# Last norm split over ScalarE and VectorE in eight banks, row transfers of two rows a partition, scatters on one wait

**Profile.** One profiled execution on the slowest core, in us unless ns is written; L12 is line 12 of the kernel. 1 busy time (PEld: TensorE's weight loads), 2 busy tenths in 40 slices (PEclk: granted clock), 3 DMA queues, 4 the chain that ended last, 5 costly groups with the idle time before them and its releaser, 6 DMA issues.

```text
span 563.8 us, 13587 instructions
## 1 busy us (share of the span) xinstructions
PE 453.5 (80%) x4006; PEld 361.2 (64%) x4006; DVE 385.9 (68%) x1330; ACT 315.8 (56%) x1134; POOL 214.8 (38%) x266
## 2 busy tenths in 40 slices
PE   6969856799999999999999874566138999992880
PEld 3445424688787878787877753342138999992880
DVE  3466646588989898999989756663726887781370
ACT  0216557599898989898978631110117777740140
POOL 6025540011313131313133426776702666665182
PEclk9979988799999999999999977665559999998895
DMA  8402999989899999999994003232543444432721
GB/s 285 103 2 77 214 198 153 112 83 114 91 110 94 106 97 102 92 109 91 123 101 124 2 29 111 85 102 89 149 104 80 141 126 139 140 94 90 282 85 71
DMA packets 92701, 63.45 MB, mean 113 GB/s; under 512 B 59640, under 2 KB 87854, under 8 KB 92462
## 3 DMA queue, kind: packets, MB, share of 16 engines
q1 hardware_dynamic: 87092, 52.66, 61.3%
q0 software_dynamic: 5568, 10.30, 5.4%
HBM read 37.51 MB, written 20.79 MB: 103 GB/s over the span
## 4 chain that ended last, share of the span: by engine, by line
PE 52%; DVE 12%; DMA 9%; issue 9%; POOL 8%; SPq 7%; ACT 2%; POOLq 0%; DVEq 0%; ACTq 0%
SPq L372 7%; PE bank L827 7%; PE bank L816 6%; DMA area_a<-qk_parts 6%; PE bank L742 3%; PE bank L509 3%; PE bank L619 3%; POOL area_b L1442 3%; DVE area_d L1170 2%; PE bank L701 2%; PE bank L663 2%; PE bank L668 2%; PE bank L679 2%; POOL x_slots L1502 1%; PE bank L704 1%
## 5 line engine op out<-in xcount | busy, mean ns | idle before, releaser
L909 ACT ACTIVATE area_d<-bank,neg_max 128x177 f32<-128x177 f32 x288 | 116.9, 417 | 30.7 <-DVE neg_max L1153 29.4
L1170 DVE SCALAR_TENSOR_TENSOR area_d<-area_d,rsum,late 128x177 f32<-128x177 f32 x288 | 105.0, 419 | 0.1
L1477 POOL TENSOR_TENSOR rsum_rep<-rsum,one 128x256 f32<-128x256 f32 x48 | 29.4, 612 | 185.6 <-DVE rsum L1179 182.5
L1515 POOL DMA_INDIRECT y_tokens<-area_c,dest_i x60 | 57.5, 959 | 51.8 <-DVE area_c L1376 34.3
L909 ACT ACTIVATION_READ_ACCUMULATOR area_d<-bank,neg_max 128x1 f32 x288 | 61.0, 212 | 0.0
L1502 POOL DMA_INDIRECT x_slots<-x,row_i x46 | 46.3, 1007 | 20.8 <-issue 12.4
L916 ACT ACTIVATE area_d<-bank 128x369 f32<-128x369 f32 x96 | 45.8, 477 | 3.5 <-PE bank L686 2.9
L1158 DVE TENSOR_REDUCE neg_max<-bank 128x2 f32<-128x354 f32 x96 | 47.6, 496 | 0.0
L1153 DVE TENSOR_REDUCE neg_max<-bank 128x1 f32<-128x177 f32 x96 | 32.4, 337 | 19.3 <-PE bank L663 18.8
L827 PE MATMUL bank<-w_up,area_c 128*128 x240 | 43.9, 327 | 0.3 <-ACT area_c L992 0.3
L816 PE MATMUL bank<-x_hi,slot_w 128*128 128x256 f32 x180 | 42.3, 311 | 0.3 <-DVE x_lo L1364 0.3
(11 more groups left out here) (191 smaller groups left out, 1251.2 us busy)
## 6 DMA issues: line engine op xcount, KB each, us to landing
area_a<-qk_parts SPq DMA_DIRECT2D x128, 72.0 KB, 5.1
area_a<-qk_parts SPq DMA_DIRECT2D x128, 66.4 KB, 5.5
qk_parts<-area_b SPq DMA_DIRECT2D x18, 354.0 KB, 4.9
x_rows<-x_slots SPq DMA_DIRECT2D x30, 193.0 KB, 2.5
area_c<-y_tokens SPq DMA_DIRECT2D x8, 384.0 KB, 5.8
area_a<-in_x_patch SPq DMA_DIRECT2D x6, 392.0 KB, 4.9
hn_b<-area_h SPq DMA_DIRECT2D x16, 144.0 KB, 2.6
x<-x SPq DMA_DIRECT2D x5, 384.0 KB, 3.0
```

The lines of the kernel that those rows point to most:

```text
L909: ins = fn(e1[k % 2][:, w, :], src[w], ACT.Exp, bias=neg_max[k % 2][:, w:w + 1], accum_out=sum1[k % 2][:, w:w + 1])
L1170: ins = v.scalar_tensor_tensor(out=att[k % 2][:, at:at + N], in0=e1[k % 2][:, w, :], scalar=rsum1[k % 2][:, w:w + 1], in1=mask[:], op0=ALU ...
L1515: pool.indirect_dma_start(out=y_dram[:, :], out_offset=bass.IndirectOffsetOnAxis(ap=dest_i[:, i, h:h + 1], axis=0), in_=y_slot[i % YBUF][: ...
```

**Starting point.**

| | before |
|---|---|
| runs, median (lowest to highest) | 565.43 us (564.04 to 567.51) |
| profiled execution, its own time | 565.67 us |
| its span in the trace | 563.8 us |
| PE, PEld busy | 453.5 us (80%), 361.2 us (64%) |
| DVE, ACT, POOL busy | 385.9 us (68%), 315.8 us (56%), 214.8 us (38%) |
| chain that ended last | PE 52%, DVE 12%, DMA 9%, issue 9%, POOL 8%, SPq 7%, ACT 2% |

**Computes.**

```python
def _layer_norm(t, gamma, beta):
    mu = jnp.mean(t, axis=-1, keepdims=True)
    var = jnp.mean(jnp.square(t - mu), axis=-1, keepdims=True)
    return (t - mu) * jax.lax.rsqrt(var + LN_EPS) * gamma + beta

logits = _gelu(x @ w1 + b1) @ w2 + b2
routing = jax.nn.softmax(logits, axis=-1)
topv, topi = jax.lax.top_k(routing, 2)
sparse = ...                       # the two gates of a token, made to sum to 1
z = _gelu(jnp.einsum('bsh,ehd->bsed', x, down_w) + down_b)
expert_out = jnp.einsum('bsed,edh->bseh', z, up_w)
moe_out = jnp.einsum('bseh,bse->bsh', expert_out, sparse)
return _layer_norm(x + moe_out, gamma, beta)        # inside: h = h + this
```

**Patch.** The zero fills and the tile loads put rows 2p and 2p+1 of a tile on partition p, as one piece of 1,544 bytes, in place of rows p and 128+p; `place` follows. The loaded tile is now contiguous, so ScalarE's copy of columns 128 to 191 goes to a buffer of its own, written twice. The scatter of results no longer waits for `dest_done` beside `slot_out`. In the last norm the sums go through four pairs of banks; GpSimd's work there is gone. ScalarE takes the square root and applies scale and shift from PSUM; VectorE takes the reciprocal and the shift, multiplies by gamma and adds the residual.

```diff
-    load(x_dram[row, :].rearrange("(s p) c -> p s c", p=128),
-         fill[:].unsqueeze(1).to_broadcast([128, HALF, XW]), x_filled)
+    load(x_dram[row, :].rearrange("(p s) c -> p (s c)", p=128), fill, x_filled)
...
-    rows = x_dram[bass.ds(row, SLOT), :].rearrange("(s p) c -> p s c", p=128)
-    load(x_rows[i % XBUF][:, :, 0:XW], rows, x_in[i % XBUF])
+    rows = x_dram[bass.ds(row, SLOT), :].rearrange("(p s) c -> p (s c)", p=128)
+    load(x_rows[i % XBUF][:].rearrange("p s c -> p (s c)"), rows, x_in[i % XBUF])
...
 def widen(i):
-    x = x_rows[i % XBUF]
+    x = x_rows[i % XBUF][:, :, 1 + F0:XW].unsqueeze(2).to_broadcast([128, HALF, 2, F1])
     act.wait_ge(x_in[i % XBUF], 16 * (i // XBUF) + 16)
-    fn(x[:, :, XW:XR], x[:, :, 1 + F0:XW], ACT.Copy).then_inc(widened, 1)
+    fn(twice[i % 2][:], x, ACT.Copy).then_inc(widened, 1)
...
 # TensorE, last part
-    if n >= 2:
-        pe.wait_ge(summed, n - 1)
+    if n >= 4:
+        pe.wait_ge(scaled, n - 3)
     for t in tiles_of(n):
         s = t % QSUB
-        o = bank[token_bank(n) + s // 2][...]      # 2 * (n % 2)
+        o = bank[sum_bank(n) + s // 2][...]        # 2 * (n % 4)
...
 # ScalarE, last part
+fn(sum_k[:, 0:1], eps, ACT.Sqrt)
 for n in range(NQ):
-    act.wait_ge(rstdy_done, n + 1)
-    act.wait_ge(summed, n + 1)
-    for s in range(len(tiles_of(n))):
-        y = y_raw[n % 2][:, s, :]
-        ins = fn(y, y, ACT.Copy, scale=rstd_y[n % 2][:, s:s + 1])
+    act.wait_ge(mv_done, n + 1)
+    fn(std_y[n % 2][:, 0:subs], mv[n % 2][:, 0:subs, 1], ACT.Sqrt, bias=eps).then_inc(std_done, 1)
+    act.wait_ge(shift_done, n + 1)
+    for s in range(subs):
+        ins = fn(y_raw[n % 2][:, s, :], bank[sum_bank(n) + s // 2][...], ACT.Identity,
+                 scale=rstd_y[n % 2][:, s:s + 1], bias=shift_y[n % 2][:, s:s + 1])
     ins.then_inc(scaled, 1)
...
 # VectorE, last part: the four (y - mean) * gamma of a group are gone
+def finish(n):
+    dve.wait_ge(scaled, n + 1)
+    v.tensor_tensor(y, y, gamma[:].unsqueeze(1).to_broadcast([QT, len(tiles), C]), ALU.mult).then_inc(rescaled, 1)
+    dve.wait_ge(rescaled, n + 1)
+    v.tensor_tensor(h, y, h, ALU.add).then_inc(y_done, 1)
+def shifts(n):
+    dve.wait_ge(std_done, n + 1)
+    v.reciprocal(rstd_y[u][:, 0:subs], std_y[u][:, 0:subs]).then_inc(fin_rstd, 1)
+    dve.wait_ge(fin_rstd, n + 1)
+    v.scalar_tensor_tensor(out=shift_y[u][:, 0:subs], in0=mv[u][:, 0:subs, 0], scalar=-1.0,
+                           in1=rstd_y[u][:, 0:subs], op0=ALU.mult, op1=ALU.mult).then_inc(shift_done, 1)
+for n in range(NQ):
+    sum_statistics(n)                              # bn_stats and bn_aggr, as before
+    shifts(n)
+    if n >= 1:
+        finish(n - 1)
+finish(NQ - 1)
...
 # GpSimd
 for i in range(NSLOT):
-    pool.wait_ge(dest_done, i + 1)
     pool.wait_ge(slot_out, i + 1)
     for h in range(HALF):
         pool.indirect_dma_start(...)               # y_slot -> y_tokens
-def final_deviation(n): ...
-def add_residual(n): ...
...
-"place": (q[:, None] + 128 * np.arange(HALF)).astype(f),
+"place": (HALF * q[:, None] + np.arange(HALF)).astype(f),
```

More of the change, by code:

```diff
@@ L68 @@
 XW = C + 1
-XR = 1 + C + F1
 XROWS = E * REGION + SLOT
@@ L174, in build @@
         slot_w = [sb(f"slot_w{u}", [128, 3, ED], F32R) for u in range(2)]
-        x_rows = [sb(f"x_rows{u}", [128, HALF, XR]) for u in range(XBUF)]
+        x_rows = [sb(f"x_rows{u}", [128, HALF, XW]) for u in range(XBUF)]
+        twice = [sb(f"twice{u}", [128, HALF, 2, F1]) for u in range(2)]
         x_hi, x_lo = ([sb(f"{name}{u}", [128, 2, SLOT], F32R) for u in range(2)] for name in ("x_hi", "x_lo"))
         area_e = sb("area_e", [128, 9216 + 2 * TPAD + 8960 + 5440 - 9216 - QTILE * (TOPK * XW + C) - 2 * 3 * ED
-                      - XBUF * HALF * XR - 4 * 2 * SLOT])
+                      - XBUF * HALF * XW - 2 * HALF * 2 * F1 - 4 * 2 * SLOT])
         def carve(area, at, shape, dt=F32):
@@ L226, in build @@
         xn, o = carve(area_c, 0, [TT, NTILE, C])
-        w_tok, _ = carve(area_c, o, [128, KP, C])
+        w_tok, o = carve(area_c, o, [128, KP, C])
+        fill, _ = carve(area_c, o, [128, HALF * XW])
         z, y_slot, y_tok, o = [None] * 2, [None] * YBUF, [None] * NQ, 0
@@ L280, in build @@
         n_tiles, tiles_to = sb("n_tiles", [128, E]), sb("tiles_to", [128, E])
-        fill = sb("fill", [128, XW])
         fill_at = sb("fill_at", [QT, E], I32)
@@ L301, in build @@
         mv = [sb(f"mv{u}", [QT, QSUB, 2]) for u in range(2)]
-        rstd_y = [sb(f"rstd_y{u}", [QT, QSUB]) for u in range(2)]
-        vy = sb("vy", [QT, QSUB])
+        std_y, rstd_y, shift_y = ([sb(f"{name}{u}", [QT, QSUB]) for u in range(2)] for name in ("std_y", "rstd_y", "shift_y"))
         patch_in = [sem(f"patch_in{k}") for k in range(KP)]
@@ L322, in build @@
         widened = sem("widened")
-        exp_ready, exp_done, gates, gate_done, diag_done, y_mm, scaled, summed = (sem(n) for n in
-            ("exp_ready", "exp_done", "gates", "gate_done", "diag_done", "y_mm", "scaled", "summed"))
+        exp_ready, exp_done, gates, gate_done, diag_done, y_mm, scaled, rescaled = (sem(n) for n in
+            ("exp_ready", "exp_done", "gates", "gate_done", "diag_done", "y_mm", "scaled", "rescaled"))
         expert_w_in = sem("expert_w_in")
@@ L343, in build @@
         down_mm, z_done, up_mm = (sem(n) for n in ("down_mm", "z_done", "up_mm"))
-        fin_dve, mv_done, vy_done, rstdy_done, y_done = (sem(n) for n in
-            ("fin_dve", "mv_done", "vy_done", "rstdy_done", "y_done"))
+        fin_dve, mv_done, std_done, shift_done, y_done = (sem(n) for n in
+            ("fin_dve", "mv_done", "std_done", "shift_done", "y_done"))
         y_stored = sem("y_stored")
+        fin_rstd = sem("fin_rstd")
         block = ctx.enter_context(nc.Block())
@@ L356, in token_bank, with sum_bank @@
             return 2 * (n % 2)
+        def sum_bank(n):
+            return 2 * (n % 4)
         def slot_banks(i):
@@ L800, in rows_in @@
                     last = tp(bank[xb][:, SLOT + 128 * h:SLOT + 128 * h + 128],
-                              x[:, 1 + F0:XR], ident[:])
+                              twice[i % 2][:, h, :, :].rearrange("p k c -> p (k c)"), ident[:])
                 last.then_inc(xs_mm, 1)
@@ L848, in _ @@
                     pe.wait_ge(xs_lo, NSLOT)
+                    pe.wait_ge(diag_done, QTILE)
+                if n == 1:
                     pe.wait_ge(z_done, NSLOT)
-                    pe.wait_ge(diag_done, QTILE)
-                if n >= 2:
-                    pe.wait_ge(summed, n - 1)
+                if n == 2:
+                    pe.wait_ge(slot_out, NSLOT)
+                if n == 3:
+                    pe.wait_ge(pos_read, NQ)
+                    pe.wait_ge(plan, 1)
+                if n >= 4:
+                    pe.wait_ge(scaled, n - 3)
                 for t in tiles_of(n):
                     s = t % QSUB
-                    o = bank[token_bank(n) + s // 2][:, C * (s % 2):C * (s % 2) + C]
+                    o = bank[sum_bank(n) + s // 2][:, C * (s % 2):C * (s % 2) + C]
                     mm(o, ident[:], x2[0][:, t, 1:XW], start=True, stop=False)
@@ L1019, in _ @@
                     widen(i + 3)
+            fn(sum_k[:, 0:1], eps, ACT.Sqrt)
             for n in range(NQ):
-                act.wait_ge(rstdy_done, n + 1)
-                act.wait_ge(summed, n + 1)
-                for s in range(len(tiles_of(n))):
-                    y = y_raw[n % 2][:, s, :]
-                    ins = fn(y, y, ACT.Copy, scale=rstd_y[n % 2][:, s:s + 1])
+                subs = len(tiles_of(n))
+                act.wait_ge(mv_done, n + 1)
+                if n >= 2:
+                    act.wait_ge(shift_done, n - 1)
+                fn(std_y[n % 2][:, 0:subs], mv[n % 2][:, 0:subs, 1], ACT.Sqrt, bias=eps).then_inc(std_done, 1)
+                act.wait_ge(shift_done, n + 1)
+                if n >= 2:
+                    act.wait_ge(y_done, n - 1)
+                for s in range(subs):
+                    ins = fn(y_raw[n % 2][:, s, :], bank[sum_bank(n) + s // 2][:, C * (s % 2):C * (s % 2) + C], ACT.Identity,
+                             scale=rstd_y[n % 2][:, s:s + 1], bias=shift_y[n % 2][:, s:s + 1])
                 ins.then_inc(scaled, 1)
@@ L1046, in _ @@
             v.memset(ones_e[:], 1.0)
-            v.memset(fill[:], 0.0)
+            v.memset(fill, 0.0)
             v.memset(before[:, 0, :], 0.0)
@@ L1389, in _, with sum_statistics @@
             slot_results(NSLOT - 1)
-            for n in range(NQ):
+            def sum_statistics(n):
                 subs = range(len(tiles_of(n)))
@@ L1395, in _ @@
                 for s in subs:
-                    ins = v.bn_stats(stats[:, s, :], bank[token_bank(n) + s // 2][:, C * (s % 2):C * (s % 2) + C])
+                    ins = v.bn_stats(stats[:, s, :], bank[sum_bank(n) + s // 2][:, C * (s % 2):C * (s % 2) + C])
                 ins.then_inc(fin_dve, 1)
@@ L1399, in _ @@
                 if n >= 2:
```

(15 more changed lines are left out.)

**Estimate beforehand.** The prediction took the fills to end the wait before the tiles, TensorE to bound the tile loop and VectorE to pace the last norm: 565.4 - 3.0 (fills) + 1.5 (norm) = 563.9 us, between 560.3 and 567.5.

**Effect.** Run time went down by 1.6%.

The changed kernel takes 557.15 us (median of 4 runs, 554.87 to 557.56) against 565.3 us (564.04 to 567.51): a ratio of 0.9843, 95% interval 0.9803 to 0.9884. It is 8.2 us faster where 1.5 us were forecast.

The account below looks back on a forecast made before the run.

Parts of the forecast that it names:

- the sum at its end: Whole kernel: 565.4 - 3.0 + 1.5 = 563.9 us; the norm's cost compares GpSimd's last add, 553.5, with a new end of 555.0.
- The norm's own cost: Last norm: VectorE paces at 4.2 us a group against TensorE's 3.9 before, ending at 555.0; costs 1.5 us.
- The four pairs of banks: Last norm: the free banks buy nothing, since TensorE did not wait for them.
- The fills were counted at 3.0 us: Gap before expert tiles: one piece a partition ends fill issue about 4.9 us earlier; register reads stay, so 3.0 us gained.
- The loop only moves: Loop of the 30 expert tiles: bound by TensorE, so it only moves in time.
- The dropped wait: Loop of the 30 expert tiles: the dropped wait is counted as 0.
- The forecast's slower case: Fills keep 1.13 us each and a longer root round trip makes VectorE take 4.7 us a group: about 568.5 us.

**Why the prediction missed the time.**

The forecast was 563.9 us, from 560.3 to 567.5; the kernel took 557.15 us against 565.3. That the time fell at all, as forecast, is luck: the fills, which were to bring the gain, changed nothing measurable, and the norm, which was to cost 1.5 us, brought all of it (with the new norm alone, the kernel before took 555.58 us in place of 563.92). The main cause of the gain is GpSimd's closing drain. It ends 10.0 to 10.1 us after GpSimd's last instruction, and the program ends with the last drain. Before the change that instruction was the last residual add, which ended at 553.5 us, so the span ran to 563.8, while SyncE, behind the last store, was done at 555.8. The change took GpSimd out of the norm, its drain ended at 525.5 us in the shadow of other work, and the span ended at 555.4. With a GpSimd instruction of 0.20 us put back behind the last add, the changed kernel took 564.11 us against 563.92 before; with the same instruction two groups earlier, 559.89 us.

- **The step that failed is the sum at its end.** The prediction compared the end of VectorE's last add with the end of GpSimd's (a cost of 1.5 us) and took what lies behind the last add as the same on both sides. It was 10.27 us before and 2.41 after: a term of 7.9 us that the sum did not have. The trace of before showed it: the last store lands 1.6 us after its issue, yet the span goes on 10 us behind the last add, with no compute engine busy. The prediction did not ask what filled that time, nor which engine's list ended last.
- **The norm's own cost was right in mechanism and sign.** VectorE was forecast to pace at 4.2 us a group and to end the norm 1.5 us later than before. It paces at 4.09 us, and from the first statistics to the last add the norm takes 25.53 us instead of 24.55: 1.0 us longer. The four pairs of banks were forecast to buy nothing; VectorE does not wait for TensorE from the third group on, but no run isolates them.
- **The fills were counted at 3.0 us; 0.8 us of that is shown, and it did not reach the time.** The forecast hoped for half the issue time with half the pieces. The eight counted fills went from 9.05 to 8.23 us of issue, so most of their pace is set by something else than the number of pieces. A single issue instruction went from 372 to 341 ns. Up to the first tile load the two traces differ by 2.1 us, but 1.3 of it lies behind the last fill's issue, where the old form was as short as the new in another trace (2.85 us against 2.93). With the new fills, tile loads and copy alone in the kernel before, the time was 563.93 us, a ratio of 1.0003 (0.9979 to 1.0027).
- **"The loop only moves" failed.** From the first tile load to the load of results it went from 104.81 to 105.51 us. To the end of TensorE's last matmul of the loop it went from 96.7 us, in two traces with the old rows, to between 97.77 and 98.27 in three with the new: 1.0 to 1.6 us longer, which takes back what the fills gain. Which part of the new rows does it is not shown.
- **The dropped wait was counted as 0** and is worth 0.5 us on GpSimd's last scatters in the traces; its share of the time was not measured.
- **The forecast's slower case is off in its sum.** Without the 3.0 us, and with 0.5 us more in each of four groups, its terms come to 568.9 us and not about 568.5.

On the issue, the Trainium skill, "DMA: Bandwidth & Descriptors", section "Anatomy of one DMA — SWDGE (gpsimd) path", under "Where the ~2 µs actually goes", lists descriptor generation as small, with many descriptors emitted before the incremental cost shows; it describes a DMA that GpSimd issues. The fills, which SyncE issues, agree as far as their issue instruction shows it: half the pieces took 31 ns off 372.

On the drain, the Trainium skill, "VectorE: DVE Perf Modes", section "The DRAIN you can't avoid", puts the drains of preamble and postamble at about 12 ns on all five engines. At this program's closing line only SyncE's drain is as short, at 7 ns; GpSimd's is over only 10 us after its last instruction, and here the measurement decides.

**What to carry to other kernels.**

Look at what lies between the last useful instruction and the end of the span, and at the closing line's instruction of each engine: the engine whose drain ends last sets the end, and the wait list may name another. GpSimd's drain ended 10 us after its last instruction in all six traces here, so its last instruction should come 10 us or more before the last store lands; in this kernel that took 7.9 us off the end, although VectorE took over its work and needed 1.0 us more for the norm. A gain in front of a loop counts only once the loop has been seen to keep it.

**What was not expected of the hardware.**

- GpSimd's closing drain ends 10.0 to 10.1 us after its last instruction whatever that was: a scatter (515.45 to 525.5 us), an add of 576 values a partition (553.53 to 563.6), or an add of 4 values (551.45 to 561.5 and 545.20 to 555.3). The drains of TensorE, VectorE and ScalarE ended within 0.1 us of their last instruction (547.5, 550.5 and 551.8 us before the change).
- A GpSimd scatter with two waits ahead of it started 0.78 us after VectorE's copy that the second waits for, with one wait 0.27 us, each in three traces.
- TensorE's granted clock fell from full speed to 0.5 of it in the expert loop in one trace of six, after a wait of 1.78 us, and eight matmuls took 2.78 us in place of 1.47; in another trace it stayed at full speed behind a wait of 1.85 us.
